# Two graph layers on one core: the last sweep over A reads A plus S from DRAM, and its blocks are split into high and low parts

## What was changed

A tensor `a_plus_s` in DRAM takes a copy of A: SyncE's queue copies its 64 blocks from DRAM to DRAM, 20 of them between the loads of the first sweep, the others in the search. VectorE turns each neighbour's number into the place of its entry in the blocks, GpSimd adds the parts up, and an indirect DMA that accumulates adds the similarities to the copy, 128 entries of 4 bytes each, 16 such DMAs for a group of 512 nodes. The early tiles and the last sweep read this sum. The gathers, the scaling of the gathered rows, their sums and their transposes are gone. The first four blocks of the last sweep stay plain; the other 44 are split into high and low parts, and the scaled features (now in `h1`) too, as `u_hi` and `u_lo`, with three float32r matmuls for each tile. The early tiles follow the search by three groups of nodes instead of two. The last chunk's end is done in two halves.

```diff
-TURN_FIRST = 13
-TURN_STEP = 6
-ROW_SLOTS = 3
+LEAD = 4
+EARLY_BEHIND = 3
+FINISH_AFTER = (8, 10, 12, 17, 25, 33, 41, 47)
+COPY_FROM, COPY_STEP = 25, 2
+OUT_SLOTS = 3
...
+    SPLIT3_AT = THIRD_AT + LEAD
     twice = [n < SECOND_AT and s < r for n, (r, s) in enumerate(BLOCKS)]
-    split = {n: m for m, n in enumerate(n for n in range(THIRD_AT) if n >= SECOND_AT or twice[n])}
+    split = {n: m for m, n in enumerate(n for n in range(len(BLOCKS))
+                                        if SECOND_AT <= n < THIRD_AT or n >= SPLIT3_AT or twice[n])}
...
+    sum_d = nc.dram_tensor("a_plus_s", (N * N, 1), F32, kind="Internal").ap()
+    sum_blocks = sum_d.rearrange("(c g p m) o -> c g p (m o)", c=CHUNKS, g=GROUPS, p=P)
...
-        feat_c = region("feat_c", 80, [P, TILES, P])
+        u_hi = region("u_hi", 80, [P, TILES, P], F32R)
         early_tiles = region("early_tiles", 96, [P, TILE_SLOTS, EARLY, CHUNK])
-        gathered = [region(f"gathered{s}", o, [P, K * NEAR, P]) for s, o in enumerate((32, 40, 72))]
-        y_all = region("y_all", 48, [P, N])
-        near_sum = region("near_sum", 0, [P, 2, K, P])
-        out_sb = region("out_sb", 66, [P, ROW_SLOTS, K, P])
+        u_lo = region("u_lo", 0, [P, TILES, P], F32R)
+        out_sb = region("out_sb", 16, [P, OUT_SLOTS, K, P])
+        a_parts3 = [region(f"a3_{x}", o, [P, 2, K, CHUNK], F32R) for x, o in (("hi", 32), ("lo", 48))]
...
+        sum_tiles = sum_blocks.rearrange("c g p (k n) -> g k p c n", k=K)
...
+        def a_parts(n):
+            return [part[:, split[n] % 2] for part in (a_parts2 if n < THIRD_AT else a_parts3)]
+
+        def prod3(c):
+            return prod_t if c % 2 == 0 else deg_part
...
-                    if before >= THIRD_AT or (before < SECOND_AT and not twice[before]):
+                    if before not in split:
                         sp.wait_ge(pe_blocks, before + 1)
-                    if before < THIRD_AT:
+                    if before < SECOND_AT or before in split:
                         sp.wait_ge(dve_blocks, before + 1)
                 r, s = BLOCKS[n]
-                sp.dma_start(slot(n).rearrange("p k n -> p (k n)"), at_d[r, s]).then_inc(load_done[n % SLOTS], DMA)
+                if n >= THIRD_AT and (n == THIRD_AT or s == 0):
+                    sp.wait_ge(added[r], K * NEAR * DMA)
+                of = at_d if n < THIRD_AT else sum_blocks
+                sp.dma_start(slot(n).rearrange("p k n -> p (k n)"), of[r, s]).then_inc(load_done[n % SLOTS], DMA)
+
+            def copy(m):
+
+                c, g = divmod(m, GROUPS)
+                sp.dma_start(sum_blocks[c, g], at_d[c, g]).then_inc(copied[c], DMA)
             def load_tiles(i):
                 for k in range(K):
                     if i * K + k >= TILE_SLOTS:
                         sp.wait_ge(tile_used, i * K + k + 1 - TILE_SLOTS)
-                    sp.dma_start(early_tile(k), at_tiles[i, k][:, 0:EARLY, :]).then_inc(tile_in[k], DMA)
+                    sp.dma_start(early_tile(k), sum_tiles[i, k][:, 0:EARLY, :]).then_inc(tile_in[k], DMA)
             for g in range(GROUPS):
                 sp.dma_start(x_sb[:, g * K:(g + 1) * K, :], x_tiles[:, g * K:(g + 1) * K, :]).then_inc(x_in[g], DMA)
                 if g % 2 == 1:
                     load(g // 2)
-            for n in range(GROUPS // 2, THIRD_AT + SLOTS):
+            copies = 0
+            for n in range(GROUPS // 2, THIRD_AT):
                 load(n)
+                if COPY_FROM <= n < SECOND_AT and (n - COPY_FROM) % COPY_STEP == 0:
+                    copy(copies)
+                    copies += 1
             sp.wait_ge(pe_blocks, THIRD_AT)
-            for i in range(GROUPS - 1):
+            for i in range(GROUPS - EARLY_BEHIND):
+                if i > 0:
+                    sp.wait_ge(row_free, i * K)
+                while copies < min((i + 4) * GROUPS, CHUNKS * GROUPS):
+                    copy(copies)
+                    copies += 1
+                if i == 0:
+                    for c in range(EARLY):
+                        sp.wait_ge(added[c], K * NEAR * DMA)
+                load_tiles(i)
+                if i == 1:
+                    for n in range(THIRD_AT, THIRD_AT + SLOTS):
+                        load(n)
+            for i in range(GROUPS - EARLY_BEHIND, GROUPS - 1):
                 load_tiles(i)
             for n in range(THIRD_AT + SLOTS, THIRD_AT + GROUPS):
...
-                pe.wait_ge(feat_b_ready, s + 2)
+                if n < THIRD_AT:
+                    pe.wait_ge(feat_b_ready, s + 2)
+                else:
+                    pe.wait_ge(u_ready, s + 1)
+                parts = a_parts(n)
...
-                if i >= 2:
-                    pe.wait_ge(tile_in[k], (i - 1) * DMA)
-                    pe.wait_ge(feat_c_ready, i - 1)
-                    early(k, feat_c[:, t - 2 * K, :])
-
-            def turn_near(c):
...
             def weigh3(c):
-                pe.wait_ge(y3_ready, c + 2)
-                weights(c + 2 * CHUNKS, w2).then_inc(w_ready, 1)
+                pe.wait_ge(y_kept, c + 1)
+                pe.wait_ge(w_used, c + (2 * CHUNKS + 1))
+                for k in range(K):
+                    last = nc.tensor.matmul(ps_w[:, k, :], prod3(c)[:, k * P:(k + 1) * P], w2[:, :], start=True, stop=True)
+                last.then_inc(w_ready, 1)
+
+            def weigh_last(part):
+                pe.wait_ge(tail_kept, part + 1)
+                if part == 0:
+                    pe.wait_ge(w_used, 3 * CHUNKS)
+                for k in (2 * part, 2 * part + 1):
+                    last = nc.tensor.matmul(ps_last[part][:, k, :], prod3(CHUNKS - 1)[:, k * P:(k + 1) * P], w2[:, :],
+                                            start=True, stop=True)
+                last.then_inc(tail_weighed, 1)
             def late_early(i):
                 pe.wait_ge(feat_c_ready, i + 1)
                 for k in range(K):
                     pe.wait_ge(tile_in[k], (i + 1) * DMA)
-                    early(k, feat_c[:, i * K + k, :])
-
+                    early(k, h1[:, i * K + k, :])
...
+            late_early(GROUPS - EARLY_BEHIND)
             pe.wait_ge(pair_free, TILES * PAIRS + 2)
-            done = 0
-            for i, (c, g) in enumerate(THIRD):
-                if c == EARLY:
-                    if g >= GROUPS - 2:
-                        late_early(g)
-                    pe.wait_ge(feat_c_ready, g + 1)
+            for e, (c, g) in enumerate(THIRD):
+                n = THIRD_AT + e
+                if c == EARLY and g >= GROUPS - EARLY_BEHIND + 1:
+                    late_early(g)
                 if g == 0 and c >= EARLY + STREAM_BANKS:
                     pe.wait_ge(y_kept, c - STREAM_BANKS + 1)
-                plain(THIRD_AT + i, feat_c, BANK_STREAM + (c - EARLY) % STREAM_BANKS, g == 0, g == GROUPS - 1)
-                done += 1
-                m, past = divmod(done - TURN_FIRST, TURN_STEP)
-                if m >= 0 and past == 0:
-                    turn_near(m)
-                if m >= 0 and past == 2:
-                    weigh3(m)
-            turned, weighed = ((done - TURN_FIRST - late) // TURN_STEP + 1 for late in (0, 2))
-            for m in range(weighed, CHUNKS):
-                if m >= turned:
-                    turn_near(m)
-                weigh3(m)
+                bank = BANK_STREAM + (c - EARLY) % STREAM_BANKS
+                if n < SPLIT3_AT:
+                    plain(n, h1, bank, g == 0, g == GROUPS - 1)
+                else:
+                    in_parts(n, ((bank, u_hi_at, u_lo_at, g == 0, g == GROUPS - 1),))
+                for f in range(CHUNKS - 1):
+                    if e == FINISH_AFTER[f]:
+                        weigh3(f)
+            for part in range(2):
+                weigh_last(part)
...
+            def upper_u(i):
+
+                act.wait_ge(feat_c_ready, i + 1)
+                nc.scalar.activation(tiles(u_hi, i), tiles(h1, i), ACT.Copy).then_inc(u_hi_ready, 1)
...
-            def scale_rows(c, k):
...
+            similarities(GROUPS - 1)
+            upper(SPLIT3_AT)
+            upper(SPLIT3_AT + 1)
+            upper_u(GROUPS - 1)
+            for e in range(LEAD + 2, len(THIRD)):
+                upper(THIRD_AT + e)
+                for f in range(CHUNKS - 1):
+                    if e == FINISH_AFTER[f] + 1:
+                        keep(f)
+                    if e == FINISH_AFTER[f] + 4:
+                        store_out(f)
+            act.wait_ge(pe_blocks, len(BLOCKS))
...
+                if n >= SPLIT3_AT + 2:
+                    dve.wait_ge(pe_blocks, split_at[m - 2] + 1)
+                return nc.vector.tensor_tensor(a_parts(n)[1], slot(n), a_parts(n)[0].bitcast(F32), ALU.subtract)
...
-                nc.vector.tensor_copy(tiles(near, i), idx8[:, :, 0:NEAR])
+                if i > 0:
+                    dve.wait_ge(place_ready, i)
+                for part, (mask, shift) in enumerate(((P - 1, 11), (CHUNK - P, 2), (N - CHUNK, 9))):
```

(208 more changed lines are left out.)

4 lines of the change are left out of this document (removed).

## What the kernel has to compute

```python
h = relu(layernorm(x))
A1 = a * A + (1 - a) * eye                       # a = alpha
x = x + relu((A1 @ h) / A1.sum(1)[:, None] @ W.T + b)

h = relu(layernorm(x))
def lap_mul(A, x):
    d = 1 / sqrt(A.sum(-1))
    return d[:, None] * (A @ (d[:, None] * x))
z = leaky_relu(lap_mul(A, h) @ W1 + b1)          # slope 0.1
d2 = max(|z_i|^2 + |z_j|^2 - 2 z_i.z_j, 0)
S = exp(-sqrt(d2 + 1e-10) / 2)
S = where(rank of S in its row < 4, S, 0)        # 4 entries a row
out = x + lap_mul(S + A, h) @ W2 + b2
```

## The kernel as it stood

| stretch (us) | PE busy | PEld busy | DVE busy | ACT busy | POOL busy | DMA share | GB/s |
|---|---|---|---|---|---|---|---|
| 100 to 200 | 98.13 | 65.37 | 94.09 | 30.78 | 10.70 | 0.60 | 220 |
| 200 to 300 | 97.50 | 75.83 | 93.86 | 39.69 | 8.46 | 0.52 | 192 |
| 300 to 400 | 88.96 | 69.36 | 85.01 | 62.74 | 3.60 | 0.75 | 284 |
| 560 to 640 | 79.78 | 58.48 | 78.15 | 38.68 | 15.78 | 0.31 | 66 |
| 850 to 900 | 50.00 | 23.51 | 9.19 | 12.99 | 37.15 | 0.96 | 350 |
| 900 to 941 | 28.56 | 14.90 | 9.19 | 9.20 | 20.26 | 0.50 | 168 |

### One profiled run, no edit

The page is one execution under the profiler, slowest core; times in us unless marked ns, Lnnn a source line. Parts: engine busy times, 40 slices in busy tenths (PEclk is TensorE's granted clock), DMA queues, the critical chain, the costliest instruction groups (busy, mean ns, idle before and its releaser), DMA issues.

```text
span 940.8 us, 8959 instructions
## 1 busy us (share of the span) xinstructions
PE 892.4 (95%) x3266; PEld 591.7 (63%) x3266; DVE 716.8 (76%) x672; ACT 387.9 (41%) x567; POOL 219.5 (23%) x210
## 2 busy tenths in 40 slices
PE   6999999999999879998989999999999999999994
PEld 2545665777777657776767677777777544444442
DVE  6799999999989959997699999999999801111212
ACT  4322133242443557775644545454544103222222
POOL 2100000020110000000010311311302267777773
PEclk9999999999999999999999999999999999999997
DMA  9876656554636777888000222323232679999982
GB/s 331 312 280 236 267 216 253 219 185 179 224 140 220 307 272 270 310 316 286 24 1 0 56 66 58 73 63 66 57 68 56 192 260 354 335 334 370 347 314 61
DMA packets 44396, 187.70 MB, mean 200 GB/s; under 512 B 5568, under 2 KB 14656, under 8 KB 25408
## 3 DMA queue, kind: packets, MB, share of 16 engines
q1 hardware_dynamic: 34240, 174.08, 52.9%
q0 software_dynamic: 4736, 10.49, 3.6%
q10 hardware_dynamic: 5376, 2.56, 0.9%
HBM read 182.91 MB, written 4.19 MB: 199 GB/s over the span
## 4 chain that ended last, share of the span: by engine, by line
DVE 32%; DVEq 22%; POOL 15%; PE 12%; issue 12%; ACT 5%; DMA 1%; ACTq 0%; POOLq 0%
POOL gathered L1104 13%; DVEq L978 12%; DVE acc L772 8%; DVE top L977 7%; DVE idx L979 7%; PE psum L346 4%; DVEq L982 4%; DVE a_lo L778 4%; DVEq L765 3%; ACT a_hi L590 3%; PE psum L367 2%; PE psum L358 2%; PE psum L360 2%; PE psum L384 1%; POOL pow_out L1054 1%
## 5 line engine op out<-in xcount | busy, mean ns | idle before, releaser
L661 ACT ACTIVATE rows<-psum,neg_sq 128x1024 f32<-128x1024 f32 x128 | 142.2, 1117 | 146.5 <-PE psum L462 79.4
L590 ACT ACTIVATE a_hi<-ring 128x2048 fp32r<-128x2048 f32 x64 | 122.1, 1913 | 131.6 <-PE psum L367 72.5
L346 PE MATMUL psum<-ring,feat_c 128*128 128x512 f32 x384 | 167.3, 592 | 0.0
L778 DVE TENSOR_TENSOR a_lo<-ring,a_hi 128x2048 fp32r<-128x2048 f32 x64 | 146.0, 2286 | 11.6 <-ACT a_hi L590 11.3
L977 DVE MAX8 top<-rows 128x8 f32<-128x4096 f32 x32 | 141.3, 4417 | 7.7 <-ACT rows L661 6.3
L979 DVE FIND_INDEX8 idx<-top,rows 128x8 uint32<-128x4096 f32 x32 | 141.4, 4419 | 0.0
L772 DVE TENSOR_TENSOR acc<-acc,ring 128x2048 f32<-128x2048 f32 x56 | 131.2, 2343 | 5.2
L1104 POOL DMA_INDIRECT gathered<-scaled_features,idx_now x128 | 123.9, 968 | 43.9 <-issue 37.6
L346 PE MATMUL psum<-ring,feat_a 128*128 128x512 f32 x288 | 129.0, 600 | 0.0
L346 PEld LDWEIGHTS psum<-ring,feat_c 128*128 128x128 f32 x384 | 72.0, 190 | 86.1 <-issue 85.8
L358 PE MATMUL psum<-a_hi,feat_b_hi 128*128 128x512 f32 x256 | 104.4, 408 | 4.5 <-ACT a_hi L590 2.3
(11 more groups left out here) (110 smaller groups left out, 966.2 us busy)
## 6 DMA issues: line engine op xcount, KB each, us to landing
ring<-in_at SPq DMA_DIRECT2D x148, 1024.0 KB, 5.0
early_tiles<-in_at SPq DMA_DIRECT2D x32, 512.0 KB, 5.0
x_sb<-in_x SPq DMA_DIRECT2D x8, 256.0 KB, 8.3
scaled_features<-feat_c POOLq DMA_DIRECT2D x8, 256.0 KB, 2.8
gathered<-scaled_features,idx_now POOLq DMA_INDIRECT x128, 5.3
out<-out_sb ACTq DMA_DIRECT2D x8, 256.0 KB, 4.7
b_row<-in_b ACTq DMA_DIRECT2D x3, 64.0 KB, 9.7
w<-in_w ACTq DMA_DIRECT2D x2, 64.0 KB, 10.0
```

What stands on the lines that cost most here:

```text
L346: last = nc.tensor.matmul(psum[:, bank, :], feat[:, s * K + k, :], slot(n)[:, k, :], start=(first and k == 0), stop=(final and k == K - 1))
L590: nc.scalar.activation(a_parts2[0][:, m % 2], slot(n), ACT.Copy).then_inc(hi_ready, 1)
L661: nc.scalar.activation(rows[:, t % 2, q * 2 * CHUNK:(q + 1) * 2 * CHUNK], psum[:, BANK_PAIRS + 2 * (at % 2):BANK_PAIRS + 2 * (at % 2) + 2, ...
L778: return nc.vector.tensor_tensor(a_parts2[1][:, m % 2], slot(n), a_parts2[0][:, m % 2].bitcast(F32), ALU.subtract)
```

## On the chip

Change in run time: +6.3%.

The kernel became slower: 1002.36 us (median of 4 runs, 999.78 to 1004.48) against 943.04 us for the kernel before, a ratio of 1.0627 (95% interval 1.06 to 1.0654). The profiled execution has a span of 1001.1 us against 940.8.

What follows compares the result with a forecast made beforehand. VectorE was taken to set the pace until about 749 us, then TensorE's last sweep beside GpSimd's gathers, some 192 us. 943 - 21 (last stretch 171 against 192) + 2 (work moved ahead) = 924 us, range 905 to 948.

Steps and rivals of the forecast that it cites:

- The gain in the last sweep: From the last search's end to the kernel's end: 171 us against 192, a gain of 21 us.
- Blocks at the end: Split blocks of the last sweep: 2.9 us each for 44 blocks, 128 us, with a 1 MB load at 3.0 us.
- the charge for what moves ahead: Up to the search's end: 128 scatters on GpSimd, 64 MB of copies and a possible early-tile stall, 2 us for all.
- A scatter's own cost: On GpSimd in the search: about 1 us for each of 128 scatters, 16 in each 37 us of search.
- The two ways named for a slower end: Copies starving first-sweep loads (20 to 30 us), or scatters over 2 us overrunning 37 us groups; then about 955; slower 0.20.
- The stall at the first early tiles: In the search: first group's early tiles wait for the second group's scatters, perhaps stalling once; within the 2 us charge.

## Review

### Why the prediction was wrong

The main cause: in the search, GpSimd's drain, which stands there to order two small instructions, waited for the scatters ahead of it (small DMAs that add the similarities to the copy), and these landed up to 43.4 us after their issue because the DMA engines were full with the copies of A. That made gaps of 39.9 and 22.4 us on GpSimd and stalls of 30.1 and 23.5 us in the search. With the drains alone replaced by semaphores, all copies and scatters kept and still landing up to 46.0 us late, the kernel took 941.18 us where the change had taken 1002.36. With the copies alone left out for half of the chunks (the last sweep then reads A itself there, without the similarities) and all scatters and drains kept, it took 942.33 us.

**The gain in the last sweep came out as forecast, in part by luck.** Forecast were 171 us from the end of the search to the end of the kernel, against 192 before; measured are 169.8 us. A split block's matmuls started 0.23 us apart as in the second sweep, so the mechanism held. Blocks at the end followed each other at 2.77 to 2.81 us, where the forecast took 2.9, since it put a load at 350 GB/s; from 900 to 940 us the DMA moved 381. 44 blocks at 2.8 us are 123 us, not 128. In the 169.8 us, on the other side, some 7 us of waiting for a late last root are still in: with the drains replaced the stretch took 162.5 us. A sum some 8 us too long and a wait that was not in it hid each other.

**The step that failed is the charge for what moves ahead.** The prediction put the scatters, the copies in the search and the early tiles down at 2 us in all. Up to the end of the search the kernel lost 82.4 us: 3.7 us up to the start of the search, 76.1 us in four stalls, some 2.6 us in small differences. I counted the scatters' time on GpSimd against the 37 us of a group of searches, and the copies of the first sweep against its half idle DMA engines, and found room for each; the 44 copies in the search I set against nothing. I didn't ask what waits for a scatter to land when both are in flight, nor that GpSimd, ScalarE and TensorE all work in order, so that one late instruction of GpSimd holds the next root, that the similarities, these the rows of the next tile, and these the distances.

**A scatter's own cost was under-sized, and it mattered little.** Forecast was about 1 us, by the gathers' 0.97 us; an accumulating scatter took 1.55 us of GpSimd and 1.85 us from one to the next, so that a group kept GpSimd for 39 us with the drains. Without the late copies that showed as 4.2 us in three short stalls.

**The two ways named for a slower end were not the one that came.** Copies that starve the first sweep's loads were one: the search started 3.7 us late, no more. Scatters of over 2 us each were the other: they took 1.85 us. The copies hit the scatters in the search, and a group of early tiles.

**The stall at the first early tiles was foreseen and under-sized.** It took 12.0 us, and a second one of 10.5 us came from early tiles that queued behind copies and ring loads on the same queue. With the drains gone and the early tiles issued ahead of the copies, the second fell from 11.2 to 3.6 us and the kernel took 933.35 us, 1% faster than before the change. The 9 us that still lie above the forecast of 924 are a difference: up to the end of the search that run takes 20.2 us more than the kernel before (769.21 against 748.97 us) where 2 were charged, and behind it 162.7 us where 171 were forecast. The largest piece of the 20.2 is the first of these stalls, 11 us; taking it away was not tried.

The Trainium skill's "DMA: Bandwidth & Descriptors", section "Queues, rings and completion order", says that each DMA engine takes turns between the queues that have work for it, a packet at a time. The trace agrees, and it shows what the turns cost. In the run that issued all 44 copies of the search at its start, the scatters' queue (q0) and the copies' queue (q1) got through the same number of packets between 531 and 575 us (packets, MB, share of the 16 engines):

```profile
q1 hardware_dynamic: 431, 14.16, 98.2%
q0 software_dynamic: 432, 0.00, 2.0%
```

But a packet of the copies held 33 KB there, and a scatter makes 144 small ones (18432 for 128 scatters). At that rate a scatter takes some 15 us (an estimate, 44 us x 144 / 432), against 3.0 us from issue to landing alone, while GpSimd issues one every 1.85 us; so they pile up. Once the copies were through, the 1543 packets that were left took from 583 to 590 us.

That a semaphore of the producer is enough to order two instructions of GpSimd is what the Trainium skill's "GPSIMD Engine Reference" states in its section "2.1 Instruction dispatch": put a wait on the producer's completion semaphore between them. The run with the drains replaced bears it out and shows the cost: 0.1 us between the power and the scaling, where the drain took 1.5 us with an idle DMA and 39.9 us with a full one.

### What to carry to other kernels

Behind an asynchronous DMA issued by an engine, a drain of that engine can turn the DMA's landing into the engine's own time; where the drain is only to order two compute instructions, wait on the producer's semaphore. When a change adds a bulk transfer and a small one, don't only add up shares: find who waits for the small one to land, and price that wait with the bulk in flight (here 43 us, not 3); a small transfer of many packets is priced by its packets, each of which may wait for a large one. And a stage in which three engines work in order behind each other has no slack beyond its buffers: here a gap of 40 us on GpSimd cost 30 us of search.

### What the runs showed of the hardware that was not expected

GpSimd's drain behind accumulating scatters lasted as long as their landing: 1.46 us with a quiet DMA, 39.9 us behind two batches of 8 copies of 1 MB, 22.4 us behind one, and 57.5 us behind 44 copies issued together. The gap of 39.9 us ended 0.8 us after the group's last scatter had landed (700.1 against 699.3 us), and so did that of 57.5 us (589.7 against 588.9 us). The trace files it as "issue", with no releaser, so it does not show up as a wait for a DMA; the last scatter's issue and its time to landing had to be set beside it.

A copy of 1 MB from DRAM to DRAM took 3.2 us of the 16 DMA engines when 44 were issued together, near the 3.0 us of a load at 350 GB/s: the copies were not dear in themselves. What cost time, by these counts, was a large packet of theirs for each small one of the scatters (431 to 432 in 44 us). No run changed the size of the packets.
